# Retention in a decoder kernel: selection accumulated onto the cross product in two banks, second mean one step later

### What does this kernel compute?

```python
qkv = x @ W_qkv                      # q, k, v per head
ret = jnp.einsum('bhtd,bhsd->bhts', q, k) * decay
inner = jnp.einsum('bhts,bhsd->bhtd', ret, v)
cross = jnp.einsum('bhtd,hde->bhte', q, past_kv) * inner_decay
r = inner + cross
y = r.transpose(0, 1, 3, 2)
mu = y.mean(axis=(1, 2, 3), keepdims=True)      # over a whole 128 x 128 tile
var = y.var(axis=(1, 2, 3), keepdims=True)
yn = (y - mu) * jax.lax.rsqrt(var + EPS)
yn = yn * gn_weight[None, :, None, None] + gn_bias[None, :, None, None]
# then x = layernorm(x + out), row by row
```

### Which lines change?

The selection accumulates (start=False) onto the cross product in one bank, and banks 7 and 1 alternate from tile to tile; VectorE takes its statistics from that bank. The transpose moves from bank 1 to the quarter of bank 0 that the cross product had. The second mean of a tile (r_m2) is issued one step later, behind the next scores. The group norm becomes two scalar_tensor_tensor operations, the second of which also adds the residual, in place of three operations and the sum of cross product and selection. ScalarE takes over the copy of the values, the copy of the mean and the addition of epsilon. Orders within a step change on all engines, and VectorE, TensorE and ScalarE get one more step at the end. (Left out of the diff: the names of semaphores, the split of a helper into ln_stats and ln_moments, and the calls of the further steps.)

```diff
@@ -180,13 +180,12 @@
-        crs = carve(2 * D).rearrange("p (b n) -> p b n", b=2)
-        gr = carve(2 * D).rearrange("p (b n) -> p b n", b=2)
         gt1 = carve(2 * D).rearrange("p (b n) -> p b n", b=2)
-        gt2 = carve(2 * D).rearrange("p (b n) -> p b n", b=2)
+        epsc = sm[:, 96:97]
+        RB = (7, 1)
...
@@ -400,6 +399,7 @@
+            pool.memset(epsc, LN_EPS).then_inc(r_eps, 1)
...
@@ -537,21 +537,21 @@
                 if ok(t + 3):
                     stage(t + 3, 1 - par)
                 if ok(t - 2):
+                    pool.wait_ge(r_ve, t - 1)
+                    pool.tensor_tensor(gsc[:, par, 3:4], gsc[:, par, 2:3], mhalf[:, 0:1], ALU.pow).then_inc(r_rs, 1)
+                if ok(t + 2):
+                    pool.wait_ge(r_qk, t + 3)
+                    if not (num(t) and t < 0):
+                        pool.wait_ge(r_s, 2 * t + 2)
+                    pool.tensor_tensor(qexp[:, par, :, :], mid(qkT[:, par, 0:P], 4), bc(hm4[:, :].unsqueeze(2), P),
+                                       ALU.mult).then_inc(r_qe, 1)
+                if ok(t - 2):
                     ln_rstd(LN_RET + t - 2, par, 1)
                 if ok(t):
                     if not (num(t) and t < 2):
                         pool.wait_ge(lny_s, LN_RET + t - 1)
                     pool.tensor_tensor(xr[:, par, :].rearrange("p (h e) -> p h e", e=HD), tile(X, t).rearrange("p (h e) -> p h e", e=HD),
                                        bc(gnb.unsqueeze(2), HD), ALU.add).then_inc(r_xr, 1)
-                if ok(t + 2):
-                    pool.wait_ge(r_qk, t + 3)
-                    if not (num(t) and t < 0):
-                        pool.wait_ge(r_s, 2 * t + 2)
-                    pool.tensor_tensor(qexp[:, par, :, :], mid(qkT[:, par, 0:P], 4), bc(hm4[:, :].unsqueeze(2), P),
-                                       ALU.mult).then_inc(r_qe, 1)
-                if ok(t - 1):
-                    pool.wait_ge(r_ve, t)
-                    pool.tensor_tensor(gsc[:, 1 - par, 3:4], gsc[:, 1 - par, 2:3], mhalf[:, 0:1], ALU.pow).then_inc(r_rs, 1)
 
             pool.wait_ge(x_ready, LN_MOE + 3)
             at(retention, -2)
...
@@ -837,28 +837,33 @@
 
             def retention(j, par):
                 t = 2 * j + par
+                if ok(t - 2):
+                    act.wait_ge(r_m2, t - 1)
+                    A(gsc[:, par, 2:3], bank[:, RB[par], P + 1:P + 2], ACT.Identity, bias=epsc).then_inc(r_ve, 1)
                 if ok(t + 2):
                     act.wait_ge(r_tr, t + 3)
                     if not (num(t) and t < 0):
-                        act.wait_ge(r_qkv, t + 1)
-                    act.copy(xT[:, par, 0:P], bank[:, 1, 0:P]).then_inc(r_xT, 1)
-                if ok(t + 1):
-                    act.wait_ge(r_cr, t + 2)
-                    if not (num(t) and t < 1):
-                        act.wait_ge(r_r, t)
-                    act.copy(crs[:, 1 - par, :], bank[:, 0, 3 * P:4 * P]).then_inc(r_crc, 1)
-                if ok(t + 2):
+                        act.wait_ge(r_qkv, t + 2)
+                    act.copy(xT[:, par, 0:P], bank[:, 0, 3 * P:4 * P]).then_inc(r_xT, 1)
                     act.wait_ge(r_qkv, t + 3)
                     if not (num(t) and t < 0):
                         act.wait_ge(r_s, 2 * t + 2)
                         act.wait_ge(r_qe, t + 1)
                         act.wait_ge(r_cr, t + 1)
                     act.copy(qkT[:, par, :], bank[:, 0, 0:2 * P]).then_inc(r_qk, 1)
+                if ok(t - 1):
+                    act.wait_ge(r_m1, t)
+                    act.copy(gsc[:, 1 - par, 0:1], bank[:, RB[1 - par], P:P + 1]).then_inc(r_mu, 1)
+                if ok(t + 2):
+                    if not (num(t) and t < 0):
+                        act.wait_ge(r_pv, t + 1)
+                    act.copy(vpad[:, par, :, 0:HD], bank[:, 0, 2 * P:3 * P].rearrange("p (h n) -> p h n", h=NH)).then_inc(r_v, 1)
                 if ok(t):
                     act.wait_ge(r_pv, t + 1)
                     if not (num(t) and t < 2):
                         act.wait_ge(r_sel, t - 1)
                     act.copy(rpo[:, par, :, :], bank[:, 6, :].rearrange("p (r n) -> p r n", r=4)).then_inc(r_po, 1)
+            act.wait_ge(r_eps, 1)
             at(retention, -2)
             at(combine, NT - 1)
             at(retention, -1)
...
@@ -1226,48 +1236,31 @@
             def retention(j, par):
                 t = 2 * j + par
                 q = 1 - par
+                if ok(t + 1):
+                    decayed(t + 1, q, 0)
+                if ok(t - 3):
+                    ln_norm(LN_RET + t - 3, q, t - 3, 1)
+                if ok(t + 1):
+                    decayed(t + 1, q, 1)
                 if ok(t - 1):
-
                     dve.wait_ge(r_sel, t)
-                    dve.wait_ge(r_crc, t)
-                    TT(gr[:, q, :], bank[:, 7, 0:D], crs[:, q, :], ALU.add).then_inc(r_r, 1)
-                    dve.wait_ge(r_r, t)
-                    dve.bn_stats(gst[:, q, :], gr[:, q, :]).then_inc(r_d, 1)
-                    dve.wait_ge(r_d, 3 * t - 2)
+                    dve.bn_stats(gst[:, q, :], bank[:, RB[1 - par], 0:D]).then_inc(r_d, 1)
+                    dve.wait_ge(r_d, 2 * t - 1)
                     dve.sem_inc(passed_dve, 1)
                     dve.bn_aggr(gmv[:, q, :], gst[:, q, :]).then_inc(r_mv, 1)
                 if ok(t - 2):
-
                     dve.wait_ge(r_rs, t - 1)
-                    TS(gt1[:, par, :], gr[:, par, :], gsc[:, par, 0:1], gsc[:, par, 3:4], ALU.subtract, ALU.mult).then_inc(r_t1, 1)
-                    dve.wait_ge(r_t1, 2 * t - 3)
-                    TT(gt2[:, par, :].rearrange("p (h e) -> p h e", e=HD), gt1[:, par, :].rearrange("p (h e) -> p h e", e=HD),
-                       bc(gnw.unsqueeze(2), HD), ALU.mult).then_inc(r_t1, 1)
-                    dve.wait_ge(r_t1, 2 * t - 2)
                     dve.wait_ge(r_xr, t - 1)
-                    ln_stats(LN_RET + t - 2, par, gt2[:, par, :], xr[:, par, :], 1)
-                if ok(t + 1):
-                    decayed(t + 1, q, 0)
+                    dve.wait_ge(r_a, t - 1)
+                    STT(lny[:, par, 0, :], gt1[:, par, :], gsc[:, par, 3:4], xr[:, par, :], ALU.mult, ALU.add).then_inc(lny_s, 1)
+                    ln_moments(LN_RET + t - 2, par, lny[:, par, 0, :], 1)
                 if ok(t - 1):
-
-                    dve.wait_ge(r_m1, t)
-                    dve.tensor_copy(gsc[:, q, 0:1], bank[:, 7, P:P + 1]).then_inc(r_d, 1)
-                    dve.wait_ge(r_d, 3 * t - 1)
+                    dve.wait_ge(r_mu, t)
+                    STT(gt1[:, q, :].rearrange("p (h e) -> p h e", e=HD), bank[:, RB[1 - par], 0:D].rearrange("p (h e) -> p h e", e=HD),
+                        gsc[:, q, 0:1], bc(gnw.unsqueeze(2), HD), ALU.subtract, ALU.mult).then_inc(r_a, 1)
                     TT(gsc[:, q, 1:2], gmv[:, q, 0:1], gsc[:, q, 0:1], ALU.subtract).then_inc(r_d, 1)
-                    dve.wait_ge(r_d, 3 * t)
+                    dve.wait_ge(r_d, 2 * t)
                     TS(gmv[:, q, 0:1], gsc[:, q, 1:2], gsc[:, q, 1:2], gmv[:, q, 1:2], ALU.mult, ALU.add).then_inc(r_v2, 1)
-                if ok(t + 1):
-                    decayed(t + 1, q, 1)
-                if ok(t + 2):
-                    dve.wait_ge(r_qk, t + 3)
-                    if not (num(t) and t < 0):
-                        dve.wait_ge(r_pv, t + 1)
-                    dve.tensor_copy(vpad[:, par, :, 0:HD], bank[:, 0, 2 * P:3 * P].rearrange("p (h n) -> p h n", h=NH)).then_inc(r_v, 1)
-                if ok(t - 1):
-                    dve.wait_ge(r_m2, t)
-                    TS(gsc[:, q, 2:3], bank[:, 7, P + 1:P + 2], LN_EPS, None, ALU.add).then_inc(r_ve, 1)
-                if ok(t - 2):
-                    ln_norm(LN_RET + t - 2, par, t - 2, 1)
             at(retention, -2)
             at(combine, NT - 1)
             at(retention, -1)
...
@@ -1277,7 +1270,7 @@
-            steps(dve, retention, first=1, last=NT - 2)
+            steps(dve, retention, first=1, last=NT - 2, looped=4)
...
@@ -1675,36 +1669,34 @@
 
             def retention(j, par):
                 t = 2 * j + par
+                if ok(t + 1):
+                    pe.wait_ge(r_qk, t + 2)
+                    scores(t + 1, 1 - par)
+                if ok(t - 2):
+                    pe.wait_ge(r_v2, t - 1)
+                    pe.wait_ge(r_a, t - 1)
+                    MM(bank[:, RB[par], P + 1:P + 2], mean_w[:, :], gmv[:, par, 0:1], start=True, stop=True, skip_group_check=True).then_inc(r_m2, 1)
                 if ok(t + 2):
                     pe.wait_ge(r_xs, t + 3)
                     if not (num(t) and t < -1):
-                        pe.wait_ge(r_xT, t + 2)
-                    pe.transpose(bank[:, 1, 0:P], xs[:, par, :], I).then_inc(r_tr, 1)
+                        pe.wait_ge(r_qk, t + 2)
+                        pe.wait_ge(r_v, t + 2)
+                    pe.transpose(bank[:, 0, 3 * P:4 * P], xs[:, par, :], I).then_inc(r_tr, 1)
```

(34 more changed lines are left out.)

### What did one profiled run look like?

The page is one execution under the profiler, slowest core; times in us unless marked ns, Lnnn a source line. Parts: engine busy times, 40 slices in busy tenths (PEclk is TensorE's granted clock), DMA queues, the critical chain, the costliest instruction groups (busy, mean ns, idle before and its releaser), DMA issues.

```text
span 1076.3 us, 16166 instructions
## 1 busy us (share of the span) xinstructions
PE 850.6 (79%) x5467; PEld 524.4 (49%) x5482; DVE 787.9 (73%) x1249; ACT 500.9 (47%) x854; POOL 548.8 (51%) x448
## 2 busy tenths in 40 slices
PE   6956898986599996677777678998677867999875
PEld 2322343332366664233223237998455545777554
DVE  1455988987689996699999845996577776588623
ACT  2656766752267674454555422111112224477731
POOL 0009988972123322699999974774244422133322
PEclk9977999999699999799999868999889858799989
DMA  5000000000200000000000041101000000000001
GB/s 131 14 1 0 1 0 1 0 1 0 59 17 15 18 8 2 0 0 1 1 0 1 1 118 40 47 0 31 1 1 0 1 5 5 8 7 9 2 11 30
DMA packets 22884, 15.76 MB, mean 15 GB/s; under 512 B 8764, under 2 KB 19232, under 8 KB 22704
## 3 DMA queue, kind: packets, MB, share of 16 engines
q1 hardware_dynamic: 21436, 13.02, 4.6%
q10 hardware_dynamic: 1398, 2.12, 0.7%
HBM read 14.08 MB, written 1.05 MB: 14 GB/s over the span
## 4 chain that ended last, share of the span: by engine, by line
PE 31%; DVE 26%; issue 20%; POOL 15%; ACT 6%; DMA 1%; DVEq 1%; ACTq 1%; POOLq 0%; another core or an unknown queue 0%; SPq 0%
DVE arena L986 4%; POOL slots L468 3%; POOL spare L481 3%; DVE arena L1045 3%; PE bank L1349 3%; PE bank L1657 3%; DVE slotsT L986 3%; PE bank L1442 2%; PE bank L1395 2%; DVE spare L986 2%; PE bank L1509 2%; DVE arena L1047 2%; POOL spare L485 2%; PE bank L1649 2%; POOL arena L473 2%
## 5 line engine op out<-in xcount | busy, mean ns | idle before, releaser
L398 POOL TENSOR_SCALAR lnve<-lnmv 128x1 f32<-128x1 f32 (+1 forms) x72 | 21.3, 295 | 202.3 <-DVE lnmv L924 195.0
L413 POOL TENSOR_TENSOR arena<-slots,arena 128x2048 f32<-128x2048 f32 x16 | 72.0, 4526 | 96.2 <-ACT slots L664 96.2
L451 POOL TENSOR_TENSOR arena<-arena,hm 128x480 f32<-128x480 f32 x32 | 31.6, 986 | 145.5 <-ACT arena L735 145.5
L1578 PE MATMUL bank<-slots,X 128*128 128x512 f32 x128 | 69.7, 696 | 34.8 <-POOL slots L468 34.8
L1045 DVE TENSOR_REDUCE arena<-bank 128x8 f32<-128x960 f32 x64 | 73.8, 1153 | 29.0 <-PE bank L1442 20.6
L986 DVE TENSOR_TENSOR_SCAN arena<-bank,arena 128x1024 f32<-128x1024 f32 x32 | 71.3, 2269 | 26.3 <-ACT bank L677 16.3
L677 ACT ACTIVATE bank<-arena 128x508 f32<-128x508 f32 (+1 forms) x128 | 83.0, 685 | 8.7 <-DVE arena L986 3.5
L714 ACT COPY arena<-bank 120x512 f32<-120x512 f32 x128 | 69.8, 606 | 31.2 <-PE bank L1461 30.9
L473 POOL TENSOR_TENSOR arena<-slotsT,mxp 128x2048 f32<-128x2048 f32 x16 | 72.4, 4526 | 7.6 <-DVE mxp L1122 7.6
L1047 DVE TENSOR_TENSOR arena<-bank,arena 128x960 f32<-128x960 f32 x64 | 74.1, 1157 | 2.2
L1553 PE MATMUL bank<-phiT,xT 128*128 128x512 f32 x128 | 70.1, 631 | 2.0 <-DVE slots L1133 1.7
(11 more groups left out here) (254 smaller groups left out, 2153.1 us busy)
## 6 DMA issues: line engine op xcount, KB each, us to landing
rC<-in_ctx SPq DMA_DIRECT2D x32, 60.0 KB, 1.8
arena<-in_x SPq DMA_DIRECT2D x4, 256.0 KB, 3.6
arena<-in_c_decay SPq DMA_DIRECT2D x1, 1024.0 KB, 4.9
out<-X SPq DMA_DIRECT2D x4, 256.0 KB, 2.3
rC<-in_mask_Bx1xSxS_ik SPq DMA_DIRECT2D x16, 60.0 KB, 1.9
arena<-in_L_attn_conv_w ACTq DMA_DIRECT2D x1, 512.0 KB, 5.2
arena<-in_L_attn_W_in ACTq DMA_DIRECT2D x1, 256.0 KB, 3.6
arena<-in_L_ffn_W_fc SPq DMA_DIRECT2D x1, 256.0 KB, 3.0
```

Source lines behind the costliest of these rows:

```text
L413: pool.tensor_tensor(hb[(2 * q + c) % 4].rearrange("p (s n) -> p s n", s=4), Bb[:, q % 2, :].rearrange("p (s n) -> p s n", s=4), mid(dtx_a ...
L1578: ins = MM(bank[:, ACC[b], :], X[:, t, :], slots[:, t % 2, 512 * b:512 * b + 512], start=(t == 0), stop=(t == NT - 1), skip_group_check=True)
```

### How long did it take before?

| | us |
|---|---|
| median of 3 runs | 1080.45 |
| lowest and highest | 1077.53, 1080.86 |
| the profiled execution, its own time | 1078.11 |
| span of the profiled execution | 1076.3 |
| TensorE busy in the span | 850.6 (79%) |
| VectorE busy | 787.9 (73%) |
| ScalarE busy | 500.9 (47%) |
| GpSimd busy | 548.8 (51%) |

### What was predicted before the run?

The prediction took TensorE's loop through the masked queries to set the retention step at 5.8 us at full clock. From 1080.45 us it took 9.5 (about 10.5 from twelve steps, less about 1 for drain): 1071 us, range 1064 to 1079.

### Did it help?

The kernel now needs 1.6% less time.

The changed kernel takes 1063.99 us (median of 4 runs, 1062.49 to 1067.29) against 1080.65 us before (median of 4 runs, one more than in the table ahead); the ratio is 0.9836, with a 95% interval of 0.9802 to 0.9871. In a later session the unaltered changed kernel was measured again at 0.9855 (0.9795 to 0.9914).

The account below looks back on a forecast made before the run.

Parts of the forecast that it names:

- 0.9 us a step over twelve steps: Retention stage: mean gain per step with a quarter of the steps at low clock, times twelve, about 10.5 us.
- extra drain step: End of the retention stage, before the next attention: one more step, giving back about 1 us of the gain.
- the old cycle: Retention step before the change, 6.99 us: VectorE's own work, 5.47 us, and the 0.98 us wait for selection, in series.
- VectorE loses about 1.2 us: Retention step: passes, copy and one-column reads taken from VectorE, about 1.2 us, leaving some 4.3 us of work.
- TensorE's loop through the masked queries: New retention step: TensorE about 3.7 us, copy 0.56, GpSimd mask 1.04, handing over about 0.5, together 5.8 us.
- a step at a lower clock: Retention steps at granted clock 0.76: TensorE's part grows to about 4.9 us, the step to 7.0, no gain.
- The rival forecast for a slower kernel: Retention: denser TensorE granted 0.5 in half of the steps, 9.5 us each, about 1089 us; chance of slower 0.09.

### Why the prediction had most of the mechanism and missed the size

The forecast was 1071 us, a gain of 9.5 us, with a range of 1064 to 1079; measured were 1063.99 us, just below the range, and 16.7 us. The main cause of the measured gain is that a steady step of the retention fell from 6.95 to 5.51 us at the full clock (5.71 in the mean over the clocks it got), through two things that nearly add: the second mean moved out of the step's serial loop, and VectorE does less. In steps at the full clock:

| mean us of a step | VectorE's work full | less |
|---|---|---|
| old order | 6.95 | 6.11 |
| new order | 6.21 | 5.51 |

Here 6.11 is the old order with two passes left out and the copy of the values on ScalarE (1075.25 us, ratio 0.9927), 6.21 the changed kernel with 0.9 us of idle work added on VectorE (1076.24 us, ratio 0.9962). The order alone gives 0.74 us, the work alone 0.84, both 1.44. The split is rough: the added work made up about two thirds of what the change saves (VectorE was busy 5.14 us in a step at a low clock, against 4.53 in the changed kernel and about 5.45 before). Without the later second mean the rest of the change loses outright: with that mean put back into its own step the kernel took 1105.23 us, 2.1% more than before, with TensorE at a granted 0.50 in eight steps of 9.8 to 10 us; its one step at the full clock took 6.51 us.

The forecast was a sum: 0.9 us a step over twelve steps, 10.5 us, less 1 us for an extra drain step at the end. In the traces the span fell by 15.6 us, 6.1 more than that. The term that failed by most is the drain: it gave 1.9 us where it was to cost 1, 2.9 of the 6.1 us. The steps gave 11.5 us, 1.0 more than forecast, and 2.2 us came behind the retention, where nothing was forecast. Point by point:

- That the old cycle is VectorE's own work plus the selection, in series: right. With some 0.9 us of work taken away the old order's step shrank by 0.84.
- That VectorE loses about 1.2 us, leaving 4.3: nearly right. It works 4.47 to 4.67 us in steps at a low clock, but 4.4 to 5.2 us in steps at the full clock, where its pass L1255, which adds the residual, is mostly stretched.
- That TensorE's loop through the masked queries (scores, projections, copy, mask, scores) then sets the step, at 5.8 us: the loop was right but not the whole, and two terms were a little large. With half of the value product left out on TensorE the steps at the full clock took 5.11 to 5.81 us, as without; with half of the mask left out (1056.20 us) such a step was 0.4 us shorter. In the mean of the seven steps at the full clock, scores to scores took about 5.5 us: 3.54 from the scores to the end of the projections (forecast 3.7), 0.53 to the end of the copy (0.56), 1.06 for the mask (1.04), and 0.35 for the hand-overs around it (0.5). What the forecast left out is VectorE's part: where TensorE's second mean (L1678) did not wait for the corrected variance, scores to scores took 5.03, 5.42 and 5.48 us, and where it waited 0.08 to 0.24 us, 5.34 to 5.77. The chain of waits after shows both, the mask L546 in one step and, in the next, VectorE from the decay L1233 over L1255 to the corrected variance:

```profile
823.24 0.38 PE bank L1678 x2
...
825.77 0.38 ACT arena L853
...
826.32 1.16 POOL arena L546
...
827.70 1.15 PE bank L1666 x8
...
830.27 1.22 DVE arena L1233
...
832.05 1.04 DVE lny L1255
...
833.75 0.24 DVE arena L1259
```

- That a step at a lower clock takes 7.0 us, with no gain: wrong. Steps at 0.72 and 0.74 took 6.18 and 6.66 us. The forecast stretched TensorE's part and then added the copy and the mask behind it; at that clock TensorE's other work fills the time that they take, and it was busy for 6.14 of 6.18 us. In the steps this is the mechanism that failed.
- That the gain is 0.9 us times twelve: two errors that nearly cancel, which was luck. The gain was 1.28 us a step, but in nine steps: at tile 6 the changed kernel had no lead (800.06 against 800.02 us). Its first two steps behind a stop near 775 us, around a reduction over the partitions on GpSimd, ran at a granted 0.50 and 0.66 and took 8.65 and 7.45 us.
- That the extra drain step gives back 1 us: wrong in sign. From the decay of tile 15 to the next attention's reduction of tile 1 it was 33.60 us before and 31.75 after (31.66 in the second measurement), at nearly the same mean clock (0.55 and 0.57). From the last preparation of the weights on VectorE to that reduction, in the chain of waits before and then after:

```profile
888.70 0.34 DVE arena L1309
...
896.57 1.16 DVE arena L1045
```

```profile
876.50 0.34 DVE arena L1302
...
883.21 1.16 DVE arena L1055
```

That is 7.87 us before and 6.71 after: in the drain the chain of the last tiles counts, and it has fewer passes on VectorE now. The old order with less work on VectorE had 32.20 us in the drain, and the changed kernel with idle work added 32.84, so the drain goes with VectorE's work; no cost of the further step shows in these traces.
- Most of the 2.2 us behind the retention did not come back: in the second measurement of the changed kernel that stretch was only 0.75 us shorter than before. In the preparation of the next weights the same pair of matmuls took 0.72 us before (915 us) and 0.42 after (902 us), because the granted clock had already fallen in one trace and not yet in the other.
- The rival forecast for a slower kernel, a TensorE left at 0.5 by the new pattern, did not come in the changed kernel, but a TensorE left at 0.50 is what the one with the second mean put back showed.

Left open: why the full clock is granted in one step and not in another. The four runs of the changed kernel span 4.8 us. Not all of such a spread comes from the steps: of its two profiled executions the one of the second measurement was 3.67 us behind the other at the decay of tile 0, 1.43 at tile 6, 1.60 at tile 15 and 3.0 at the end. From tile 6 to tile 15 they took 51.40 and 51.57 us, against 62.95 before.

### What carries over to other kernels?

Where one engine's work and another's wait alternate in series, look for the small result that closes the loop, here one column of variances, and issue its reader one step later behind work that is ready; taking work away and moving the reader then both count. Sum a new loop from the ends and starts of consecutive instructions in the trace, look for a second engine that joins the loop, and count only the steps in which the pipeline is full. For steps at a lower clock, ask what the slowed engine can do while the others work, before adding their times. Judge an extra drain step by a tile's chain there, not by the length of a step.

### What did the runs show of the hardware that was not expected?

A pass on VectorE that reads two tiles from SBUF was held up by GpSimd. L1255 (gt1 and xr, both in SBUF) takes 0.35 us alone, and 0.81 to 1.21 us in six steps between tiles 4 and 15 where the mask of the queries on GpSimd (L546) runs beside it; it then ends about 0.15 us behind the mask. In a seventh it began 0.09 us ahead of the mask: L1255 took its 0.35 us, and the mask 1.15 in place of 1.04. After, a held-up one, and one alone:

```profile
843.74 1.04 POOL L546 TENSOR_TENSOR arena<-arena,hm 128x512 f32<-128x512 f32 x1 [1.52 <-ACT arena L853]
...
844.11 0.81 DVE L1255 SCALAR_TENSOR_TENSOR lny<-arena,xr 128x128 f32<-128x128 f32 x1
...
854.55 0.35 DVE L1255 SCALAR_TENSOR_TENSOR lny<-arena,xr 128x128 f32<-128x128 f32 x1
```

The decay pass, which has one input in PSUM, was not held up. Before (L1223) it ran beside the mask (L550) in every steady step and took 1.21 to 1.22 us, as it does alone:

```profile
794.78 1.22 DVE L1223 TENSOR_TENSOR arena<-bank,arena 128x1024 f32<-128x1024 f32 x1
...
794.81 1.04 POOL L550 TENSOR_TENSOR arena<-arena,hm 128x512 f32<-128x512 f32 x1
```

The Trainium skill, in "SBUF — State Buffer", section "Who interferes with whom", states this rule: a VectorE instruction with two SBUF inputs contends with a GpSimd instruction that reads SBUF, and the order of issue decides which of the two blocks. By that rule L1255 would end just behind a mask that came first, and the trace agrees; in one step L1255 starts 0.03 us ahead of the mask by the profile and is held up all the same, so start times this close do not tell the order.

A kernel with less work on TensorE was slower. With half of the value product left out the ratio to before was 0.9941, against 0.9836 for the changed kernel. There TensorE at 0.50 was busy 7.86 of 8.35 us in a step and was left at 0.50 for four whole steps, three of them in a row; in the changed kernel it was busy 8.65 of 8.65 us at 0.50, and the next step was granted 0.66 and the one behind it 1.00. With the second mean put back into its own step, and so a wait of 1.0 us in every step, TensorE stayed at 0.50 (1.2 GHz) through most of the stage. That the gaps are the cause was not tested apart from the changes themselves. The Trainium skill, in "TensorE: Matmul & The Clock Gate", section "What's actually happening", says that "the default state is throttled, and activity releases the throttle"; these runs agree in direction.
